# Forming the low weight parts on GpSimd instead of VectorE in a six-layer transformer

## The chip, the cores and the metric

The kernel runs on the 8 cores of one Trainium2 chip. The batch of 16 sequences is cut into 8 times 2, every core runs the same program on its own two sequences, and no core waits for another. The metric is the device time of the slowest core in microseconds (us). Engines are named as in the profile: TensorE (PE), VectorE (DVE), ScalarE (ACT), GpSimd (POOL) and SyncE (SP), which issues the DMA transfers.

## The reference

The reference is a gated delta-rule mixer followed by six transformer layers on `x` of 256 tokens by 128 features, for each sequence. What matters here is one attention layer:

```python
def attn_layer(x, Wqkv, qs, ksc, Wo):
    qkv = x @ Wqkv                       # 256 x 128 by 128 x 3072
    q, k, v = split into 16 heads of 64
    q, k = l2norm(q) * qs, l2norm(k) * ksc
    q = q * cos * scale + rotate_half(q) * sin * scale
    k = k * cos / scale + rotate_half(k) * sin / scale
    out = local_attention(q, k, v)       # windows of 32, each sees itself and the one before
    return out @ Wo
def ffn_layer(x, g, bln, W1, b1, W2, b2):
    xn = layernorm(x) * g + bln
    a, gate = split(xn @ W1 + b1)
    return a * gelu(gate) @ W2 + b2
x = attn_layer(x) + x;  x = ffn_layer(x) + x      # six times, own weights in each layer
```

## The kernel before, in words

After a front part (`delta_mixer`), the function `local_transformer` runs the six layers. A *unit* `u` is one sequence in one layer, so there are 12: units 0 and 1 are layer 0, units 2 and 3 layer 1, and so on. Each engine has a body that is written out once and run for k = 0 to 12 with `x` = unit k and `y` = unit k - 1, so that the end of one unit overlaps the beginning of the next. The order of the calls in each engine's body is the order of its work. Engines meet by semaphores alone (`need(engine, semaphore, count)`).

A unit's queries and keys come in eight chunks of 128 tokens by 512 features (`c` = 0 to 7), its values in four. A chunk goes through these steps:

- TensorE `query_key(x, c)` (line 1729) multiplies in a split form for accuracy: high part times high part, low times high, high times low. For the weights these are `w_hi` and `w_lo`, for the input `xs_hi` and `xs_lo`.
- VectorE `rotate(x, c)` (lines 1295 and 1301) makes two products with the rotation tables into `rot_a` and `rot_b`, of which there are two buffers each. So the rotation of chunk c waits until GpSimd has added chunk c - 2.
- ScalarE `square` and VectorE `sum_squares` (1309), `floors` and `polish` (1322 to 1326), with ScalarE's `roots` between, give the chunk's inverse norms `rn`, in three groups: chunks 0 to 3, 4 and 5, 6 and 7.
- GpSimd `add(x, c)` (870) adds the two products into `qk`, and `scale(x, c)` (880) multiplies by `rn`.
- TensorE `turn_qk(x, c)` (1770) turns the scaled chunk; `score` (1794, 1799) and what follows use it.

GpSimd also scales the probabilities by the reciprocal of their sums (`norm`, line 889, four times in a unit). Behind the attention of unit y come its output projection (`join_heads`, 1875), the layer norm (VectorE's `polish_norm`, TensorE's `spread`, 1900) and the feed-forward part (1914, `gelu` on ScalarE, `hidden` on VectorE at 1409, 1924). On VectorE the first `hidden` of unit y stands just ahead of `polish(x, 2)`, which gives the norms of chunks 6 and 7 of unit x. `polish_norm(y)` and `polish(x, 1)` stand behind `rotate(x, 7)`.

**Weights.** A layer's projection weights (128 by 3072, f32) are loaded into `stage` by SyncE. ScalarE's `high_weights` rounds a chunk of 512 columns to `w_hi` (`conv_hi` counts them), and `low_weights` (line 157, called a *formation* below) writes `w_lo` = `stage` - `w_hi` and counts it in `conv_lo`. There are six formations for a layer, n = 0 to 5; 0 to 3 hold queries and keys, 4 and 5 values. For layers 1 to 5 they are made while the second sequence of the layer before is at work: formations 0 to 3 in the body of an odd unit, 4 and 5 in the body after it. TensorE waits for `conv_lo` in the first unit of a layer, and SyncE waits for all six of a layer before it loads the next weights into `stage`. The rotation tables for the next layer (`next_rotation`, line 148) are made on GpSimd in the same odd units.

In the early units the rest of the mixer runs between these steps: its scan in unit 0, stream statistics in unit 1, its gate in units 1 to 4 (`gate_probs`, `mix`, `sum_mix` in unit 4).

Of the kernel before, what the change touches and what calls it, by code (L numbers as in the profile page):

```python
# [61 lines left out]
def need(eng, sem, value):  # L62

    if isinstance(value, int) and value <= 0:
        return
    eng.wait_ge(sem, value)
# [94 lines left out]
def weight_chunk(n):  # L161

    return (0, 2, 1, 3, 4, 5)[n]
# [518 lines left out]
def local_transformer(nc, state, ident, f, tail, m, a, v_d, base, out_d):  # L682
# [3 lines left out]
    with ExitStack() as stack:  # L686
# [68 lines left out]
        def pipeline(body):  # L755

            for k in range(UNITS_ALL + 1):
                body(Item(k), Item(k - 1))
# [9 lines left out]
        def group_of(c):  # L768
            return (0, 0, 0, 0, 1, 1, 2, 2)[c]
# [5 lines left out]
        def turns(x):  # L775

            return x.there and x.n == NSEQ - 1 and x.layer < DEPTH - 1
# [78 lines left out]
        @block.gpsimd  # L856
        def _(pool):
            def scale_rotation(layer):

                need(pool, S["loaded_wqkv"], layer * 32 + 32)  # L860
                need(pool, S["rotated"], (layer - 1) * NSEQ * 16)
                f.scale_rotation(nc.gpsimd, layer)

            def add(x, c):

                if not x.there:
                    return
                need(pool, S["rotated"], x.u * 16 + (2 * c + 2))
                need(pool, S["turned"], x.u * 8 + (c + 1 - QK_SLOTS))
                nc.gpsimd.tensor_tensor(qk[:, c % QK_SLOTS, :], rot_a[:, c % 2, :], rot_b[:, c % 2, :], ALU.add)\  # L870
                    .then_inc(S["added"], 1)

            def scale(x, c):

                if not x.there:
                    return
                need(pool, S["rn_steps"], (x.u * 3 + group_of(c) + 1) * POLISH)
                need(pool, S["added"], x.u * 8 + (c + 1))
                y = qk[:, c % QK_SLOTS, :].rearrange("p (h d) -> p h d", h=8)
                nc.gpsimd.tensor_tensor(y, y, rn[:, x.q, 8 * c:8 * c + 8].unsqueeze(2).to_broadcast([P, 8, DH]),  # L880
                                        ALU.mult).then_inc(S["scaled"], 1)

            def norm(x, k):

                if not x.there:
                    return
                need(pool, S["reciped"], x.u * 4 + (k + 1))
                y = pr[:, k % 2, :, :]
                nc.gpsimd.tensor_tensor(y, y, prec[:, k % 2, :].unsqueeze(2).to_broadcast([P, NPAIR, KEYS]),  # L889
                                        ALU.mult).then_inc(S["normed"], 1)  # L890

            def next_rotation(x):

                if turns(x):
                    scale_rotation(x.layer + 1)

            def centre_stream(x, i):

                if x.u != STATS:
                    return  # L900
                s = ORDER[i]
                pool.wait_ge(S["stream_mean"], i + 1)
                if i < 2:
                    pool.wait_ge(S["band_mm"], NBAND - BANDS_FRONT)
                need(pool, S["stream_squared"], i - 1)
                nc.gpsimd.tensor_tensor(tail.centred[i % 2], tail.streams[:, s, :, :],
                                        tail.sums[:, s, :].unsqueeze(2).to_broadcast([P, NB, D]), ALU.subtract)\
                    .then_inc(S["stream_centred"], 1)

            def mix(x, s):  # L910

                if x.u != MIX:
                    return
                pool.wait_ge(S["gate_steps"], GATE_STEPS)
                nc.gpsimd.tensor_tensor(tail.scaled[:, s * NB:(s + 1) * NB, :], tail.streams[:, s, :, :],
                                        tail.probs[:, :, s:s + 1].to_broadcast([P, NB, D]), ALU.mult).then_inc(S["mixed"], 1)

            def sum_mix(x):

                if x.u != MIX:  # L920
                    return
                pool.wait_ge(S["mixed"], 4)
                nc.gpsimd.tensor_tensor(tail.scaled[:, 0:2 * NB, :], tail.scaled[:, 0:2 * NB, :],
                                        tail.scaled[:, 2 * NB:4 * NB, :], ALU.add).then_inc(S["mixed"], 1)
                pool.wait_ge(S["mixed"], 5)
                nc.gpsimd.tensor_tensor(tail.mixed, tail.scaled[:, 0:NB, :], tail.scaled[:, NB:2 * NB, :], ALU.add)\
                    .then_inc(S["mixed"], 1)

            def body(x, y):
                norm(y, 1)  # L930
                norm(y, 2)
                add(x, 0)
                centre_stream(x, 0)
                norm(y, 3)
                add(x, 1)
                add(x, 2)
                mix(x, 0)
                mix(x, 1)
                centre_stream(x, 1)
                add(x, 3)  # L940
                centre_stream(x, 2)
                mix(x, 2)
                mix(x, 3)
                scale(x, 0)
                scale(x, 1)
                sum_mix(x)
                centre_stream(x, 3)
                add(x, 4)
                scale(x, 2)
                add(x, 5)  # L950
                scale(x, 3)
                scale(x, 4)
                next_rotation(x)
                scale(x, 5)
                add(x, 6)
                scale(x, 6)
                add(x, 7)
                scale(x, 7)
                norm(x, 0)

            f.zero_rooms(nc, (4, 5))
            pipeline(body)

        @block.scalar
# [300 lines left out]
        def _(dve):  # L1265
            def convert(layer, n):

                need(dve, S["conv_hi"], layer * 6 + n + 1)
                f.low_weights(nc.vector, weight_chunk(n))

            def next_weights(x, n):

                if turns(x):
                    convert(x.layer + 1, n)

            def low_half(x):

# [214 lines left out]
            def short_tap(x, k):  # L1492

                if x.u != STATS:
                    return
                out = tail.spare[:, :, :].rearrange("p (s n) d -> p s (n d)", s=GS)
                taken, tap = tail.vpad[:, :, SPAN - SHORT + 1 + k:SPAN - SHORT + 1 + k + L], tail.filt[:, k:k + 1]
                if k == 0:
                    nc.vector.tensor_scalar(out, taken, tap, None, ALU.mult).then_inc(S["short_steps"], 1)
                else:  # L1500
                    dve.wait_ge(S["short_steps"], k)
                    nc.vector.scalar_tensor_tensor(out, taken, tap, out, ALU.mult, ALU.add).then_inc(S["short_steps"], 1)

            def turn_short(x):

                if x.u != STATS:
                    return
                dve.wait_ge(S["short_steps"], SHORT)
                nc.vector.transpose(tail.streams[:, 0, :, :].rearrange("p b d -> p (b d)"),
                                    tail.spare[:, :, :].rearrange("p b d -> p (b d)")).then_inc(S["short_turned"], 1)  # L1510
# [95 lines left out]
            def turn_mix(x):  # L1606

                if x.u != MIX:
                    return
                dve.wait_ge(S["rms_steps"], NEWTON)  # L1610
                tail_step(nc.vector.tensor_tensor(tail.mixed, tail.mixed, tail.rms[:, :].unsqueeze(2).to_broadcast([P, NB, D]), ALU.mult))
                last_step()
                nc.vector.transpose(tail.turned, tail.mixed.rearrange("p b d -> p (b d)")).then_inc(S["mix_turned"], 1)
# [10 lines left out]
            def body(x, y):  # L1624
# [12 lines left out]
                first_weights(x, 5)  # L1637
                scan_u(x, 0)
                turn_mix(y)
                next_weights(y, 4)  # L1640
                short_tap(x, 1)
                top_stream(x, 0)
                top(y, 3)
# [14 lines left out]
                scan_step(x, 2)  # L1658
                scan_u(x, 3)
                rotate(x, 3)  # L1660
                next_weights(y, 5)
                turn_short(x)
                sum_stream(x, 2)
                sum_squares(x, 2)
# [34 lines left out]
                sum_squares(x, 7)  # L1699
                floors(x, 2)  # L1700
                turned_out(x, 4)
                next_weights(x, 0)
                next_weights(x, 1)
                norm_mix(x)
                hidden(y, 0)
                polish(x, 2)
# [7 lines left out]
                total(x, 0)  # L1714
                layer_out(y)
                out_add(y)
                next_weights(x, 2)
                top(x, 2)
                next_weights(x, 3)

            dve.wait_ge(S["loaded_const"], 48)
            pipeline(body)

        @block.tensor
# [521 lines left out]
```

## Time and profile before

| | before |
|---|---|
| median of 3 runs | 577.18 us (577.1 to 581.47) |
| profiled execution | 580.32 us, span of its slowest core 578.5 us |
| spans of the 8 cores | 568.2 to 578.5 us |
| TensorE matmul | 511.2 us busy, 88% of the span |
| VectorE | 431.7 us, 75%, 959 instructions |
| ScalarE | 384.3 us, 66% |
| GpSimd | 315.2 us, 54%, 297 instructions |
| granted TensorE clock of that core, mean | 0.946 of full speed |

The profile is of one execution on its slowest core, core 1. Busy shares are means over the whole span and say nothing of who waits for whom; that is read from the chain of waits and from the timelines. All places in time are microseconds from the first instruction of that core. GpSimd's spans are rough, so the distance from one start to the next is used where an exact step matters. The granted clock is 1.00 at TensorE's full 2.4 GHz and 0.50 at 1.2 GHz.

### The profile page before, as it was taken

To read this page: it belongs to the slowest core of one execution; us is meant where nothing else is said; L and a number is where in the kernel's file an instruction comes from. 1 tells how busy PE (TensorE), PEld (TensorE's weight loads), DVE (VectorE), ACT (ScalarE), POOL (GpSimd) and SP (SyncE) were. 2 spreads that over 40 slices of the span, in tenths; PEclk is the share of its full clock that TensorE was granted. 3 is DMA by queue.
4 is the path that set the end of the run, shared out by engine and by line. 5 is a ranking of instruction groups with operands and counts; after the bars stand their busy time and mean duration, and the time that the engine had idled before them with its cause. 6 is when DMAs were issued, how large, how long until landed. Compare 5 with 4: busy or idle time off the path is not lost.

```text
span 578.5 us, 16709 instructions; the slowest of 8 cores (568.2 to 578.5 us)
## 1 busy us (share of the span) xinstructions
PE 511.2 (88%) x6522; PEld 395.7 (68%) x6522; DVE 431.7 (75%) x959; ACT 384.3 (66%) x766; POOL 315.2 (54%) x297
## 2 busy tenths in 40 slices
PE   1976886897899999979999999999999999999965
PEld 1775654576686777666787777777778677777743
DVE  3495673898786877979879878799867998677612
ACT  2454152577778779648678776797677976877633
POOL 5162254385465666586556665675655757556400
PEclk9965886997999999989999999999999999999997
DMA  6952046222336434156334275331771422624300
GB/s 126 281 153 79 5 93 191 49 70 70 73 120 188 102 101 115 17 136 192 79 100 111 73 199 137 99 83 32 210 198 53 105 56 73 166 60 128 85 1 9
DMA packets 25373, 61.00 MB, mean 105 GB/s; under 512 B 3920, under 2 KB 7248, under 8 KB 24528
## 3 DMA queue, kind: packets, MB, share of 16 engines
q1 hardware_dynamic: 25296, 59.95, 38.7%
q8 instruction: 52, 0.85, 0.6%
q14 instruction: 25, 0.20, 0.1%
HBM read 47.09 MB, written 12.85 MB: 104 GB/s over the span
## 4 chain that ended last, share of the span: by engine, by line
PE 49%; POOL 20%; issue 14%; DVE 5%; ACT 1%; POOLq 0%; DVEq 0%; ACTq 0%
PE bank L1729 12%; POOL qk L870 9%; POOL qk L880 7%; PE bank L1848 7%; PE bank L1875 7%; PE bank L1799 4%; PE bank L1828 4%; PE bank L1770 3%; PE bank L1865 3%; PE bank L1914 2%; PE bank L1794 2%; PE bank L1809 1%; PE bank L1924 1%; POOL rot L148 1%; POOL pr L889 1%
## 5 line engine op out<-in xcount | busy, mean ns | idle before, releaser
L870 POOL TENSOR_TENSOR qk<-rot_a,rot_b 128x512 f32<-128x512 f32 x96 | 126.2, 1320 | 42.9 <-DVE rot_b L1301 27.5
L880 POOL TENSOR_TENSOR qk<-qk,rn 128x512 f32<-128x512 f32 x96 | 99.3, 1043 | 89.4 <-DVE rn L1326 87.4
L889 POOL TENSOR_TENSOR pr<-pr,prec 128x512 f32<-128x512 f32 x48 | 51.2, 1067 | 70.9 <-DVE prec L1360 70.9
L995 ACT ACTIVATE sq<-bank 128x512 f32<-128x512 f32 x96 | 57.9, 603 | 45.8 <-DVE rot_b L1301 45.4
L1729 PE MATMUL bank<-w_hi,xs_hi 128*128 128x512 f32 x144 | 70.0, 486 | 5.6 <-DVE w_lo L157 2.5
L1295 DVE TENSOR_TENSOR rot_a<-bank,rot 128x512 f32<-128x512 f32 x96 | 65.7, 684 | 10.3 <-PE bank L1729 8.7
L1770 PE MATMUL bank<-ident,qk 128*128 128x128 f32 x384 | 61.1, 283 | 7.2 <-POOL qk L880 3.7
L1770 PEld LDWEIGHTS bank<-ident,qk 128*128 128x128 f32 x384 | 46.0, 144 | 29.1 <-POOL qk L880 16.9
L1301 DVE TENSOR_TENSOR rot_b<-bank,rot 128x512 f32<-128x512 f32 x96 | 65.3, 680 | 0.0
L1309 DVE TENSOR_REDUCE ss<-sq 128x8 f32<-128x512 f32 x96 | 64.3, 675 | 1.2 <-ACT sq L995 0.5
L1015 ACT ACTIVATE kT<-bank 64x512 f32<-64x512 f32 x96 | 56.6, 589 | 7.4 <-PE bank L1770 6.3
L1729 PE MATMUL bank<-w_lo,xs_hi 128*128 128x512 f32 x144 | 59.6, 414 | 0.0
L1729 PE MATMUL bank<-w_hi,xs_lo 128*128 128x512 f32 x144 | 59.3, 412 | 0.0
L1848 PE MATMUL bank<-vw,pT 128*32 128x128 f32 x1536 | 51.9, 276 | 0.3
L1799 PE MATMUL bank<-kT,qT 128*32 128x128 f32 x1536 | 51.8, 277 | 0.0
L1799 PEld LDWEIGHTS bank<-kT,qT 128*32 128x32 f32 x1536 | 44.5, 112 | 4.7 <-issue 0.5
L1043 ACT ACTIVATE pT<-bank 128x512 f32<-128x512 f32 x48 | 29.1, 606 | 25.4 <-PE bank L1828 25.2
L1848 PEld LDWEIGHTS bank<-vw,pT 128*32 128x32 f32 x1536 | 39.0, 109 | 9.7 <-issue 6.6
L1875 PE MATMUL bank<-oT,wb 128*128 128x256 f32 x192 | 44.0, 383 | 0.7 <-ACT oT L1061 0.7
L1349 DVE TENSOR_REDUCE negmax<-bank 128x8 fp32r<-128x512 f32 x48 | 32.8, 684 | 14.3 <-PE bank L1799 13.8
L1034 ACT ACTIVATE pr<-bank 128x512 f32<-128x512 f32 x48 | 28.7, 597 | 19.9 <-PE bank L1809 19.6
L1875 PEld LDWEIGHTS bank<-oT,wb 128*128 128x128 f32 x192 | 36.9, 192 | 6.5 <-ACT oT L1061 0.9
(237 smaller groups left out, 1021.4 us busy)
## 6 DMA issues: line engine op xcount, KB each, us to landing
vw<-value_scratch SPq DMA_DIRECT2D x72, 256.0 KB, 5.0
value_scratch<-v SPq DMA_DIRECT2D x24, 512.0 KB, 3.3
stage<-in_wqkv SPq DMA_DIRECT2D x6, 1536.0 KB, 6.8
vw<-value_scratch SPq DMA_DIRECT2D x24, 192.0 KB, 4.3
wb<-in_wb_all SPq DMA_DIRECT2D x6, 576.0 KB, 6.7
wb<-in_wb_all SPq DMA_DIRECT2D x6, 512.0 KB, 4.5
pr<-in_band SPq DMA_DIRECT2D x2, 512.0 KB, 5.5
pT<-in_band SPq DMA_DIRECT2D x2, 512.0 KB, 6.4
```

Of the source, the lines that this page charges most:

```text
L870: nc.gpsimd.tensor_tensor(qk[:, c % QK_SLOTS, :], rot_a[:, c % 2, :], rot_b[:, c % 2, :], ALU.add)\
L880: nc.gpsimd.tensor_tensor(y, y, rn[:, x.q, 8 * c:8 * c + 8].unsqueeze(2).to_broadcast([P, 8, DH]), ALU.mult).then_inc(S["scaled"], 1)
L889: nc.gpsimd.tensor_tensor(y, y, prec[:, k % 2, :].unsqueeze(2).to_broadcast([P, NPAIR, KEYS]), ALU.mult).then_inc(S["normed"], 1)
L995: nc.scalar.activation(sq[:, c % 2, :], ps_proj[c % 2][:, :], ACT.Square).then_inc(S["squared"], 1)
L1295: nc.vector.tensor_tensor(rot_a[:, c % 2, :].rearrange("p (h d) -> p h d", h=8), ps_proj[c % 2][:, :].rearrange("p (h d) -> p h d", h=8), ...
L1301: nc.vector.tensor_tensor(rot_b[:, c % 2, :].rearrange("p (h a d) -> p h a d", h=8, a=2), swapped, sin, ALU.mult).then_inc(S["rotated"], 1)
L1309: nc.vector.tensor_reduce(ss[:, 8 * c:8 * c + 8], sq[:, c % 2, :].rearrange("p (h d) -> p h d", h=8), AX.X, ALU.add).then_inc(S["summed"], 1)
L1729: mm = nc.tensor.matmul(out[:, :], x[:, q, half * P:(half + 1) * P], w[:, cols:cols + CK], start=n == 0, stop=n == 2)
L1770: mm = nc.tensor.transpose(ps_turn[:, i * P:(i + 1) * P], qk[:, c % QK_SLOTS, i * P:(i + 1) * P], ident[:, :])
L1799: mm = nc.tensor.matmul(bank[w * WIN:(w + 1) * WIN, c * P:(c + 1) * P].rearrange("p (r n) -> p r n", r=2), qT[:, 4 * e + c, q0:q0 + WIN], ...
L1848: mm = nc.tensor.matmul(ps_o[w * WIN:(w + 1) * WIN, c * P:(c + 1) * P].rearrange("p (r d) -> p r d", r=2), pT[:, k % 2, c, w * WIN:(w + 1) ...
L1875: mm = nc.tensor.matmul(ps_c[:, 0:L], wo[:, c, :], oT[:, c, :], start=c == 0, stop=c == NPAIR - 1)
```

## The change

The call `next_weights` moves from VectorE's body to GpSimd's, where it waits for `conv_hi` and calls the same `low_weights` with GpSimd as its engine. Layer 0's formations stay on VectorE. Nothing else is changed: no shape, no buffer, no transfer.

```diff
@@ GpSimd
+            def next_weights(x, n):
+
+                if turns(x):
+                    need(pool, S["conv_hi"], (x.layer + 1) * 6 + n + 1)
+                    f.low_weights(nc.gpsimd, weight_chunk(n))
+
             def body(x, y):
                 norm(y, 1)
                 norm(y, 2)
                 add(x, 0)
                 centre_stream(x, 0)
                 norm(y, 3)
+                next_weights(y, 4)
                 add(x, 1)
+                next_weights(y, 5)
                 add(x, 2)
...
                 add(x, 4)
                 scale(x, 2)
+                next_weights(x, 0)
                 add(x, 5)
                 scale(x, 3)
                 scale(x, 4)
+                next_weights(x, 1)
                 next_rotation(x)
                 scale(x, 5)
                 add(x, 6)
                 scale(x, 6)
+                next_weights(x, 2)
                 add(x, 7)
+                next_weights(x, 3)
                 scale(x, 7)
                 norm(x, 0)
@@ VectorE
-            def next_weights(x, n):
-
-                if turns(x):
-                    convert(x.layer + 1, n)
...
                 turn_mix(y)
-                next_weights(y, 4)
                 short_tap(x, 1)
...
                 rotate(x, 3)
-                next_weights(y, 5)
                 turn_short(x)
...
                 turned_out(x, 4)
-                next_weights(x, 0)
-                next_weights(x, 1)
                 norm_mix(x)
                 hidden(y, 0)
...
                 out_add(y)
-                next_weights(x, 2)
                 top(x, 2)
-                next_weights(x, 3)
```

On GpSimd, in the second half of unit 9 (additions are line 870, scalings 880, the rotation tables 148), the order was:

```order
L870 TENSOR_TENSOR qk<-rot_a,rot_b 128x512
L880 TENSOR_TENSOR qk<-qk,rn 128x512
L870 TENSOR_TENSOR qk<-rot_a,rot_b 128x512
L880 TENSOR_TENSOR qk<-qk,rn 128x512 x2
L148 TENSOR_TENSOR rot<-rot_base,stage 128x256 x2
L880 TENSOR_TENSOR qk<-qk,rn 128x512
L870 TENSOR_TENSOR qk<-rot_a,rot_b 128x512
L880 TENSOR_TENSOR qk<-qk,rn 128x512
L870 TENSOR_TENSOR qk<-rot_a,rot_b 128x512
L880 TENSOR_TENSOR qk<-qk,rn 128x512
```

The same stretch now, from scaling 2 to scaling 7 (formations are line 157):

```order
L880 TENSOR_TENSOR qk<-qk,rn 128x512
L157 TENSOR_TENSOR w_lo<-stage,w_hi 128x512
L870 TENSOR_TENSOR qk<-rot_a,rot_b 128x512
L880 TENSOR_TENSOR qk<-qk,rn 128x512 x2
L157 TENSOR_TENSOR w_lo<-stage,w_hi 128x512
L148 TENSOR_TENSOR rot<-rot_base,stage 128x256 x2
L880 TENSOR_TENSOR qk<-qk,rn 128x512
L870 TENSOR_TENSOR qk<-rot_a,rot_b 128x512
L880 TENSOR_TENSOR qk<-qk,rn 128x512
L157 TENSOR_TENSOR w_lo<-stage,w_hi 128x512
L870 TENSOR_TENSOR qk<-rot_a,rot_b 128x512
L157 TENSOR_TENSOR w_lo<-stage,w_hi 128x512
```

A formation stands ahead of addition 5, one ahead of the rotation tables, one ahead of addition 7 and one between addition 7 and scaling 7.

On VectorE, in the same unit, the stretch that ends with the norms of chunks 6 and 7 was as follows (1309 and 1318 sum and floor the squares, 1397 copies a turned chunk, 1409 is the first gating product, 1326 ends the root):

```order
L1309 TENSOR_REDUCE ss<-sq 128x8
L1318 TENSOR_SCALAR ss<-ss 128x16
L1397 COPY qT<-bank 128x4x128
L157 TENSOR_TENSOR w_lo<-stage,w_hi 128x512 x2
L1409 SCALAR_TENSOR_TENSOR gate<-bank,par_all,gate 128x256
L1322 TENSOR_TENSOR rn_t<-rn 128x16
L1324 SCALAR_TENSOR_TENSOR rn_t<-rn_t,ss 128x16
L1326 SCALAR_TENSOR_TENSOR rn<-rn_t,rn 128x16
```

The formations 0 and 1 stood between the copy and the gating product, and that place is now empty.

## Rows read from the trace of the kernel before

**Rows 1.** The page, part 4: shares of the chain that ended last.
```profile
PE 49%; POOL 20%; issue 14%; DVE 5%; ACT 1%; POOLq 0%; DVEq 0%; ACTq 0%
```
**Rows 2.** Groups by line, shapes apart: count, busy us and mean ns, idle before.
```profile
L870 POOL TENSOR_TENSOR qk<-rot_a,rot_b 128x512 f32<-128x512 f32 x96 | 126.2, 1320 | 42.9 <-DVE rot_b L1301 27.5 <-PE bank L1770 14.1 <-DVE rot_a L1295 1.0
...
L157 DVE TENSOR_TENSOR w_lo<-stage,w_hi 128x512 fp32r<-128x512 f32 x36 | 36.8, 1037 | 0.2
```
**Rows 3.** Timeline of GpSimd in unit 9: start, us, instruction, idle before and releaser.
```profile
451.32 1.29 POOL L870 TENSOR_TENSOR qk<-rot_a,rot_b 128x512 f32<-128x512 f32 x1
452.56 1.05 POOL L880 TENSOR_TENSOR qk<-qk,rn 128x512 f32<-128x512 f32 x1
455.04 1.04 POOL L880 TENSOR_TENSOR qk<-qk,rn 128x512 f32<-128x512 f32 x1 [1.43 <-DVE rn L1326]
456.04 1.42 POOL L148 TENSOR_TENSOR rot<-rot_base,stage 128x256 f32<-128x256 f32 x2
...
458.42 1.72 POOL L870 TENSOR_TENSOR qk<-rot_a,rot_b 128x512 f32<-128x512 f32 x1
461.66 1.04 POOL L880 TENSOR_TENSOR qk<-qk,rn 128x512 f32<-128x512 f32 x1 [1.52 <-DVE rn L1326]
462.66 1.27 POOL L870 TENSOR_TENSOR qk<-rot_a,rot_b 128x512 f32<-128x512 f32 x1
464.08 1.04 POOL L880 TENSOR_TENSOR qk<-qk,rn 128x512 f32<-128x512 f32 x1
```
**Rows 4.** Timeline of TensorE at the turn of chunk 7, units 1, 3, 9.
```profile
151.27 0.66 PE L1770 MATMUL bank<-ident,qk 128*128 128x128 f32 x4 [0.20 <-POOL qk L880]
...
230.40 0.63 PE L1770 MATMUL bank<-ident,qk 128*128 128x128 f32 x4 [0.19 <-POOL qk L880]
...
465.17 0.66 PE L1770 MATMUL bank<-ident,qk 128*128 128x128 f32 x4 [0.24 <-POOL qk L880]
```
**Rows 5.** Timeline of VectorE in unit 9, rotation 7 to root 2.
```profile
452.71 0.69 DVE L1295 TENSOR_TENSOR rot_a<-bank,rot 128x512 f32<-128x512 f32 x1
...
457.44 3.24 DVE L157 TENSOR_TENSOR w_lo<-stage,w_hi 128x512 fp32r<-128x512 f32 x2
460.61 0.47 DVE L1409 SCALAR_TENSOR_TENSOR gate<-bank,par_all,gate 128x256 f32<-128x256 f32 x1
...
461.41 0.17 DVE L1326 SCALAR_TENSOR_TENSOR rn<-rn_t,rn 128x16 f32<-128x16 f32 x1
```
**Rows 6.** Timeline of ScalarE in unit 9, the three gelus of unit 8.
```profile
458.94 1.21 ACT L1116 ACTIVATE gate<-bank,par_all 128x256 f32<-128x256 f32 x3
```
**Rows 7.** Timeline of VectorE in unit 1, the rotation of chunk 7.
```profile
135.73 0.68 DVE L1295 TENSOR_TENSOR rot_a<-bank,rot 128x512 f32<-128x512 f32 x1
```
**Rows 8.** Timeline of TensorE in unit 3, the mixer's gate ahead of the spread.
```profile
217.72 1.88 PE L2036 MATMUL bank<-g_shared,g_w2x 128*128 128x512 f32 x4
...
219.87 0.61 PE L1900 MATMUL bank<-ident,rstd 128*128 128x128 f32 x4
```
**Rows 9.** Timeline of VectorE in unit 10, formation 4 and the rotation of chunk 3.
```profile
469.44 1.53 DVE L157 TENSOR_TENSOR w_lo<-stage,w_hi 128x512 fp32r<-128x512 f32 x1
...
478.24 0.69 DVE L1295 TENSOR_TENSOR rot_a<-bank,rot 128x512 f32<-128x512 f32 x1 [0.27 <-PE bank L1729]
```
**Rows 10.** Timeline of GpSimd in unit 10, additions 1 and 2.
```profile
476.70 2.53 POOL L870 TENSOR_TENSOR qk<-rot_a,rot_b 128x512 f32<-128x512 f32 x2
```
**Rows 11.** Timeline of TensorE in unit 4, the second value product.
```profile
249.78 0.48 PE L1729 MATMUL bank<-w_hi,xs_hi 128*128 128x512 f32 x1 [2.49 <-DVE w_lo L157]
```
**Rows 12.** Stretches of unit 4: us, busy PE PEld DVE ACT POOL, clock, DMA, GB/s.
```profile
247.30:249.70 2.40, 0.00 (x0) 0.00 (x0) 2.40 (x5) 0.97 (x3) 2.40 (x3) 1.00 0.00 0
251.10:254.50 3.40, 3.40 (x10) 2.64 (x9) 2.78 (x7) 1.20 (x4) 2.82 (x4) 0.50 0.92 264
```

## The prediction

> **What bounds the kernel now.** I read the page first, then the chain of waits, then the merged timeline of each engine around the places that the diff names. The page's chain of the work that ended last gives TensorE 49% of the span and GpSimd 20%, VectorE only 5% [rows 1]: an edit that frees VectorE has little to win by itself, and one that loads GpSimd is judged by where in GpSimd's queue the load falls, not by GpSimd's 54% busy share.
>
> The timeline tells where GpSimd sets the end. I follow unit 9, the second sequence of layer 4, which forms layer 5's weights. From the first additions after the attention output projection to the last scaling, TensorE takes its query/key chunks from GpSimd as they come: add, scale, add, scale, back to back [rows 3]. The last scaling (chunk 7) ends at 465.12, and TensorE's turn of that chunk starts at 465.17, after 0.24 us idle put down to GpSimd; units 1 and 3 show the same wait, 0.20 and 0.19 us [rows 4]. From there TensorE runs without a gap to the next unit's output projection. So in a unit that forms weights, whatever makes the scaling of chunk 7 later makes the rest of the kernel later, with almost no slack.
>
> **What the change costs, part by part.** Thirty formations move (six for each of layers 1 to 5); layer 0's six stay.
>
> *Price of one on GpSimd.* The trace has none there. The nearest row is the addition of two plain f32 tensors of 128x512: a span of 1.28 to 1.29, and 1.24 from its start to the start of what follows (451.32 to 452.56) [rows 3]. The ends: 1.00, the same step for a scaling, whose second operand is a short broadcast (455.04 to 456.04), and 1.72, an addition beside a formation on VectorE (458.42) [rows 3]. A formation reads two plain tensors, as the addition does, so I take 1.24 and keep both ends.
>
> *Formations 2 and 3 (the tail).* They come after scaling 6 and after addition 7, so both lie between scaling 6 and scaling 7. Today scaling 7 starts 2.42 after scaling 6 (461.66, 462.66, 464.08): 1.00 for the scaling and 1.42 for the addition, of which 0.18 beyond the usual 1.24 is a wait for its own result [rows 3]. That wait is covered once formation 3 stands behind the addition. New distance: 1.00 + 3 x 1.24 = 4.72, so **2.30 later in each of five units, 11.50 in all**. Behind scaling 7 stand the first scaling of probabilities on GpSimd and TensorE's turn of chunk 7 with all that follows it; nothing of this is cover.
>
> *Formation 0 (the head).* It stands between scaling 2 and addition 5, so that addition ends at 453.85 instead of 452.61 [rows 3]. VectorE's rotation of chunk 7 reuses the buffers that this addition reads, and it starts at 452.71 [rows 5]. With a hand-over of 0.05 (as from 465.12 to 465.17 [rows 3, 4]) it starts at 453.90, 1.19 later. Queued behind it on VectorE are the polishing of the layer norm's root and of the chunk norms, hence the spread, the feed-forward products, the gelus, the first gating product and, behind that, the root that releases scaling 6. Against this stands what VectorE no longer does: its two formations end at 460.68, and the gating product starts at 460.61 although the last gelu ended at 458.94 + 1.21 = 460.15 [rows 5, 6]; gone, it starts 0.05 after the gelu, 0.41 earlier. Net **0.78 in units 5, 7 and 9, 2.34 in all**. In unit 1 the rotation of chunk 7 starts at 135.73 behind statistics on VectorE [rows 7], long after addition 5, and in unit 3 TensorE's four products of 1.88 from 217.72 stand before the spread at 219.87 anyway [rows 8]; there I put nothing, and name those as the cover. If the cover fails, each costs 1.19.
>
> *Formation 1.* It goes between scaling 4 and the two products for the rotation tables. GpSimd then idles 1.52 before scaling 6, and addition 6 loses the 0.44 by which it is above 1.28 [rows 3]: 0. What hides it is the feed-forward work between.
>
> *Formations 4 and 5 (next unit).* They come before additions 1 and 2. VectorE's formation 4 took 1.53, from 469.44, ahead of everything that leads to these additions [rows 9]; without it GpSimd's third and fourth scaling of probabilities come about that much earlier, which pays formation 4's 1.24. The rotation of chunk 3 waits for addition 1 (the first of the pair at 476.70) but starts at 478.24 for TensorE's sake, 0.25 after it [rows 9, 10]. Formation 5 delays additions 2 and 3, whose readers come microseconds later: 0. If the lead is lost, about 1.0 in each of five units. In unit 4 there is a gain: TensorE idles 2.49 until 249.78, waiting for VectorE's formation 5 [rows 11]. With VectorE ahead by part of formation 4's time, I take 1.0 back, between 0.4 and 1.5.
>
> *Queues.* No DMA is issued by a moved instruction. SyncE's load of the next layer's weights waits for all six formations; the sixth comes out at nearly the same place in the unit, and the load has a whole unit to land: 0. On GpSimd each formation now waits for ScalarE's high part; ScalarE's order puts each of these copies ahead of the place that GpSimd's order gives the formation: 0.
>
> *The sum.* 11.50 + 2.34 - 1.0 = **12.8 us**. The profiled execution took 580.32 (span 578.5 and 1.8 around it); it would take 593.2. It lies 3.1 above the median of the three runs, 577.18, so the median after would be **590.0**. At a price of 1.00 the sum is 5 x 1.82 + 3 x 0.54 - 1.0 = 9.7 (586.9), at 1.72 it is 5 x 3.26 + 3 x 1.26 - 1.0 = 19.1 (596.3).
>
> *The clock.* I put it at nothing net. After TensorE's idle stretch of 2.4 us in unit 4 the granted clock was 0.50 for 3.4 us [rows 12], which is 1.7 us of TensorE's time. That stretch shrinks with the wait for the formation; the one before the turn of chunk 7 grows from 0.20 to 2.50 in unit 1 (0.20 + 2.30), so that one drop may go and one come. In units 5, 7 and 9 it comes to 0.24 + 2.30 at most [rows 4], and to less where the score products ahead of it move too, as in unit 3.
>
> **Rivals.**
> 1. *The clock falls at every turn of chunk 7.* For it: the new waits are near the idle 2.4 us that a drop followed [rows 12]. Against: four of the five should be shorter. 5 x 1.7 = 8.5 on top: 598.5. Chance 0.15.
> 2. *Only the tail counts.* If the feed-forward chain has slack that I don't see, formation 0 is hidden and VectorE's lead is paid out in full: 11.50 - 1.5, or 7.6 at the price of 1.00: 584.8 to 587.2. Chance 0.10.
> 3. *Not slower: the collisions go away.* VectorE's 36 formations took 1.04 in the mean [rows 2], while a rotation, of the same size, takes 0.69 [rows 5]; and GpSimd's additions average 1.32 where 1.28 is the plain one, 96 of them: 126.2 - 122.9 = 3.3 [rows 2, 3]. If these blocked additions, and not the order of the queue, set the end, and if the moved work falls into GpSimd's idle time, then 3.3, 1.0 (unit 4) and 3 x 0.41 come off: 571.6. It decides from the point at which GpSimd's idle time lies behind scaling 6; the rows show it before scaling 6 [rows 3]. Chance 0.05, with most of its gain unlikely even then. The Trainium skill, "SBUF — State Buffer", section "Who interferes with whom", says that a VectorE instruction with two SBUF inputs and a GpSimd instruction that reads SBUF cannot run together, and the second to issue waits for the first. The trace agrees on the collision: the pair of formations at 457.44 took 3.24, and the addition beside it 1.72 [rows 3, 5].
> 4. *The change doesn't do what it says*, since GpSimd waits for ScalarE's high part: then the formation's turn comes before the copy. One microsecond of that in each of the five tails gives 590.0 + 5 = 595. Chance 0.03.
>
> The forecast itself has 0.67, with 587 to 596.5 as its own range.
>
> **How the numbers follow.** Rival 2's low end and rival 1 bound the range: 585 to 598.5 leaves out rival 3 and the ends of the others, about 0.15. About 1% (5.8 us) is what a measurement can tell from no change. Slower by over 1% means over 583.0: forecast, rivals 1, 2 and 4, less a little: 0.93. Rival 3 splits into within 1% (above 571.4, nearly all of it), and I add a little for errors shared by all the terms: 0.05 within, 0.02 faster.
>
> **What would show it.** In the profile after, line 157 stands on GpSimd 30 times at about 1.28, and on VectorE 6 times. In units 1, 3, 5, 7 and 9 scaling 7 starts 4.7 after scaling 6, and TensorE's idle time before the turn of chunk 7, put down to GpSimd, is about 2 us or more. In units 5, 7 and 9 the rotation of chunk 7 starts right after addition 5, a good microsecond later than now within its unit. Units 2, 6, 8 and 10 are as long as now. I am wrong if scaling 7 comes late but the unit does not get longer, if a formation costs far from 1.24, or if the granted clock drops in the turns.

## The result and the profile after

The changed kernel took 594.68 us (median of 4 runs, 591.86 to 600.21), the kernel before 577.59 us in the same comparison (4 runs): a ratio of **1.029, 95% interval 1.020 to 1.038**, so it is slower by 17.1 us. The forecast was 590.0. The profiled execution took 591.86 us (span 590.1), where 593.2 was forecast. Some executions, of the kernel before too, take longer with the cores of a die at a lower granted clock; ratios and intervals leave them out, the medians beside them don't.

The page of the changed kernel: part 1 (busy time, share, instructions), part 4 (the chain that ended last, by engine and by line), and two groups of part 5.

```profile
PE 510.6 (87%) x6522; PEld 393.8 (67%) x6522; DVE 409.1 (69%) x929; ACT 385.4 (65%) x766; POOL 348.1 (59%) x327
...
PE 45%; POOL 23%; issue 14%; DVE 7%; ACT 2%; POOLq 0%; DVEq 0%; ACTq 0%
...
L870 POOL TENSOR_TENSOR qk<-rot_a,rot_b 128x512 f32<-128x512 f32 x96 | 122.6, 1282 | 42.0 <-DVE rot_b L1308 27.5
...
L1771 PE MATMUL bank<-ident,qk 128*128 128x128 f32 x384 | 61.5, 284 | 22.1 <-POOL qk L880 19.4
```

GpSimd's share of the chain rose from 20% to 23% [rows 1]. TensorE's query/key turns, at 61.5 us of work, now stand behind 22.1 us of idle time, 19.4 of it put down to GpSimd's scaling. In the kernel before it was this:

```profile
L1770 PE MATMUL bank<-ident,qk 128*128 128x128 f32 x384 | 61.1, 283 | 7.2 <-POOL qk L880 3.7
```

The additions average 1.28 us instead of 1.32 [rows 2]: the collisions that they had with VectorE's formations did go away, and the kernel is slower all the same.

The same groups by line, shapes kept apart (count, busy us and mean ns, idle before), for the formation:

```profile
L157 POOL TENSOR_TENSOR w_lo<-stage,w_hi 128x512 fp32r<-128x512 f32 x30 | 38.3, 1276 | 0.0
...
L157 DVE TENSOR_TENSOR w_lo<-stage,w_hi 128x512 fp32r<-128x512 f32 x6 | 3.9, 678 | 0.0
```

And GpSimd's timeline in unit 9 of the changed kernel (start, us, instruction, idle before and its releaser), from formation 0 to scaling 7, to be read beside [rows 3]:

```profile
459.99 1.29 POOL L157 TENSOR_TENSOR w_lo<-stage,w_hi 128x512 fp32r<-128x512 f32 x1
461.24 1.28 POOL L870 TENSOR_TENSOR qk<-rot_a,rot_b 128x512 f32<-128x512 f32 x1
...
464.96 1.04 POOL L880 TENSOR_TENSOR qk<-qk,rn 128x512 f32<-128x512 f32 x1 [1.43 <-DVE rn L1333]
465.96 1.27 POOL L157 TENSOR_TENSOR w_lo<-stage,w_hi 128x512 fp32r<-128x512 f32 x1
...
471.48 1.04 POOL L880 TENSOR_TENSOR qk<-qk,rn 128x512 f32<-128x512 f32 x1 [0.64 <-DVE rn L1333]
472.48 1.27 POOL L157 TENSOR_TENSOR w_lo<-stage,w_hi 128x512 fp32r<-128x512 f32 x1
473.71 1.27 POOL L870 TENSOR_TENSOR qk<-rot_a,rot_b 128x512 f32<-128x512 f32 x1
474.94 1.26 POOL L157 TENSOR_TENSOR w_lo<-stage,w_hi 128x512 fp32r<-128x512 f32 x1
476.16 1.03 POOL L880 TENSOR_TENSOR qk<-qk,rn 128x512 f32<-128x512 f32 x1
```

From scaling 6 (471.48) to scaling 7 (476.16) it is 4.68 us, where it was 2.42. A formation moves what follows by 1.22 to 1.25 us (474.94 to 476.16, 459.99 to 461.24).

**How the runs are compared.** I follow the starts of scalings 0, 2, 4, 6 and 7 of every unit and note by how much later than in the kernel before each comes, from one to the next; I call that a *step*. From unit 2 on (unit 3 where the early clock differs, see the experiments), most steps agree between the cores of a kernel, and between chips, within about 0.03 us; larger differences mostly stand where a fall of the clock lies in or just ahead of them.

On core 5, the slowest, the last scaling comes 16.9 us later against unit 1's first one than on core 1 of the kernel before: 11.4 from scaling 7 (five steps of 2.27), 3.45 from scalings 4 and 6 of units 5, 7 and 9 (three of 1.15), 0.08 from those of unit 3, -0.90 at the start of unit 4, 0.36 in unit 6, 3.04 at the starts of units 2 and 8 where the clock fell, and -0.5 in unit 1. The last stems from the core compared: from scaling 2 to scaling 4 it took 8.30 us, five other cores of the kernel before 7.63, and core 5 now 7.62. What stands ahead of unit 1 differs from core to core: its first scaling starts at 114.4 to 125.1 us on the cores of the kernel before, at 125.1 on core 1, and at 120.3 on core 5 now. That is 4.8 us in favour of the change, which is why the two profiled executions lie only 11.5 us apart.

The turns of chunk 7 in units 1, 3, 5, 7 and 9 on TensorE, core 5 of the changed kernel, beside [rows 4]:

```profile
148.28 1.11 PE L1771 MATMUL bank<-ident,qk 128*128 128x128 f32 x4 [2.47 <-POOL qk L880]
...
231.14 0.66 PE L1771 MATMUL bank<-ident,qk 128*128 128x128 f32 x4 [2.28 <-POOL qk L880]
...
316.90 0.66 PE L1771 MATMUL bank<-ident,qk 128*128 128x128 f32 x4 [1.77 <-POOL qk L880]
...
396.64 0.66 PE L1771 MATMUL bank<-ident,qk 128*128 128x128 f32 x4 [2.30 <-POOL qk L880]
...
477.25 0.66 PE L1771 MATMUL bank<-ident,qk 128*128 128x128 f32 x4 [2.28 <-POOL qk L880]
```

Waits of 0.19 to 0.25 us, and none in unit 5, have become 1.77 to 2.47. After some of them the granted clock falls. Two stretches, behind the turns of units 7 and 9 (us, busy time of PE, PEld, DVE, ACT, POOL, the granted clock, DMA):

```profile
397.30:400.70 3.40, 3.40 (x44) 2.29 (x48) 1.08 (x2) 1.28 (x3) 0.29 (x1) 0.50 0.02 5
...
477.50:480.90 3.40, 3.40 (x81) 2.49 (x79) 1.65 (x4) 2.08 (x4) 0.70 (x1) 1.00 0.02 5
```

At 0.50 (1.2 GHz) TensorE does 44 matmuls in 3.4 us, at 1.00 (2.4 GHz) 81; the next unit's first scaling then comes 1.56 us later in the first case and 0.00 in the second. Over the eight cores and five units there are 19 such falls in 40 turns, each beginning between 0.2 us ahead of the turn's start and 1.5 us behind it: 6 of 8 cores in unit 1, 5 in unit 3, none in unit 5, 7 in unit 7, 1 in unit 9.

### The profile page after: what moved, and what is told of

It reads as the page before. It is cut to its first block, busy times and chain, and to the rows that moved or that the text cites. A ratio compares the mean times of both kernels' runs of the same rounds, so it can differ in the third digit from the quotient of the medians.

```text
span 590.1 us, 16709 instructions; the slowest of 8 cores (584.0 to 590.1 us)
## 1 busy us (share of the span) xinstructions
PE 510.6 (87%) x6522; PEld 393.8 (67%) x6522; DVE 409.1 (69%) x929; ACT 385.4 (65%) x766; POOL 348.1 (59%) x327
## 4 chain that ended last, share of the span: by engine, by line
PE 45%; POOL 23%; issue 14%; DVE 7%; ACT 2%; POOLq 0%; DVEq 0%; ACTq 0%
PE bank L1730 11%; POOL qk L870 9%; POOL qk L880 7%; PE bank L1849 6%; PE bank L1876 6%; PE bank L1800 5%; POOL w_lo L157 4%; PE bank L1829 3%; PE bank L1771 3%; PE bank L1866 3%; PE bank L1795 2%; PE bank L1915 2%; PE bank L1810 1%; DVE rot_b L1308 1%; POOL rot L148 1%
## 5 line engine op out<-in xcount | busy, mean ns | idle before, releaser
L870 POOL TENSOR_TENSOR qk<-rot_a,rot_b 128x512 f32<-128x512 f32 x96 | 122.6, 1282 | 42.0 <-DVE rot_b L1308 27.5
L1771 PE MATMUL bank<-ident,qk 128*128 128x128 f32 x384 | 61.5, 284 | 22.1 <-POOL qk L880 19.4
L1730 PE MATMUL bank<-w_lo,xs_hi 128*128 128x512 f32 x144 | 58.4, 406 | 0.0
L1800 PE MATMUL bank<-kT,qT 128*32 128x128 f32 x1536 | 53.9, 285 | 0.0
```

Source lines behind the costliest of these rows:

```text
L1730: mm = nc.tensor.matmul(out[:, :], x[:, q, half * P:(half + 1) * P], w[:, cols:cols + CK], start=n == 0, stop=n == 2)
L1771: mm = nc.tensor.transpose(ps_turn[:, i * P:(i + 1) * P], qk[:, c % QK_SLOTS, i * P:(i + 1) * P], ident[:, :])
L1800: mm = nc.tensor.matmul(bank[w * WIN:(w + 1) * WIN, c * P:(c + 1) * P].rearrange("p (r n) -> p r n", r=2), qT[:, 4 * e + c, q0:q0 + WIN], ...
```

## The experiments

Each kernel ran beside the kernel before on the same chip. The latter took 586 us where the first four kernels ran, and the last; 577 us where the other three ran. On the two slower chips the granted clock of most cores is mostly 0.81 up to some 184 us, so steps are read from unit 3 on there, or on cores without that stretch.

**The tail back on VectorE.** A set tells which formations stand on GpSimd; the others get their old place on VectorE.

```
+ON_POOL = (0, 1, 4, 5)
-                if turns(x):
+                if turns(x) and n in ON_POOL:
```

The edit also lets each engine wait, where the series passes from one to the other, for the formation before; no such wait shows in this run or the next.

> Formations 2 and 3 go back to VectorE's old places; 0, 1, 4 and 5 stay on GpSimd as in the change. Theory (the place in GpSimd's order sets the cost: 2.27 us a unit came from the two formations between scaling 6 and scaling 7): scaling 7 comes on time again in all five odd units, the waits of some 2.3 us ahead of the turn of chunk 7 go, and with them the stretches at granted clock 0.50 that followed them. Left are the head's 1.15 us in units 5, 7 and 9, 0.1 in unit 3, 0.4 in unit 6 and -0.9 in unit 4: 3.0 us, so about 580.5 us, ratio 1.004 to 1.007. Rival (GpSimd's load as such costs, in whatever place: 17 us for 30 formations): two thirds of it stay, about 589 us, ratio 1.02.

Measured: 593.64 us beside 586.37, ratio 1.011 (1.003 to 1.020). GpSimd's timeline in unit 9, scaling 6, addition 7, scaling 7 (start, us, instruction):

```profile
455.47 1.04 POOL L881 TENSOR_TENSOR qk<-qk,rn 128x512 f32<-128x512 f32 x1 [0.66 <-DVE rn L1343]
456.47 1.27 POOL L871 TENSOR_TENSOR qk<-rot_a,rot_b 128x512 f32<-128x512 f32 x1
457.88 1.04 POOL L881 TENSOR_TENSOR qk<-qk,rn 128x512 f32<-128x512 f32 x1
```

The distance is 2.41 again in all five units, and no clock falls in any turn of chunk 7 from unit 3 on. Head steps: 1.13 to 1.17 us in units 5, 7 and 9, 0.08 in unit 3. On core 3, the one with the shortest span, the steps from unit 3 on sum to 3.7 us, or 1.006, where the theory put it. (Its unit 2 begins 1.18 later. The clock had fallen ahead of unit 1's turn of chunk 7, and core 7 of the kernel before has the same step, 20.63 us where its other cores have 19.4.) The measured ratio lies above the expected one, and its interval holds 1.006 and reaches the rival's 1.02, so the steps decide: the two thirds that the rival names would have to be somewhere in them. Unit 4 gave nothing back here.

**The tail alone.** The same edit with the other set.

```
+ON_POOL = (2, 3)
```

> Only formations 2 and 3 are on GpSimd, in the change's places; 0, 1, 4 and 5 are back on VectorE. Theory: scaling 7 comes 2.27 us later in each odd unit, 11.4 us in all, and the head's steps are gone (0 in units 5, 7 and 9). The wait ahead of the turn of chunk 7 is then some 2.4 us in all five units, because no late chunk ahead of it shortens it, and the granted clock falls to 0.50 after between two and five of them, at 1.55 us each: 577.6 + 11.4 + 3.1 to 7.8 = 592 to 597 us. If the clock's falls cost nothing net, 589. Rival (load as such): one third of 17 us, about 583.5 us.

Measured: 604.97 us beside 586.37; no interval was to be had. The profiled execution took 595.87, 9.5 us above the median of the kernel before, where 14.5 to 19.2 were expected; of one execution that decides little, and the steps are read instead. Steps: 2.26 to 2.28 at scaling 7 in every odd unit, 0.00 at scalings 4 and 6 in units 5, 7 and 9. The turns of units 5 and 7 on TensorE, core 0:

```profile
319.88 0.66 PE L1787 MATMUL bank<-ident,qk 128*128 128x128 f32 x4 [2.04 <-POOL qk L881]
...
397.82 0.68 PE L1787 MATMUL bank<-ident,qk 128*128 128x128 f32 x4 [2.51 <-POOL qk L881]
```

and the stretch behind the latter:

```profile
398.30:401.70 3.40, 3.40 (x42) 2.19 (x40) 0.83 (x2) 1.18 (x2) 0.47 (x1) 0.50 0.10 21
```

The wait is 2.37 in unit 3 and 2.50 to 2.52 in units 7 and 9, but 2.04 in unit 5, where some 2.4 had been expected too. In units 3 to 9 the clock falls in 12 of 32 turns, at 1.4 to 1.6 us each in units 5, 7 and 9. So these waits, with nothing else of the change, bring the falls back; the kernel before and the other seven experiments, in which formations 2 and 3 stand elsewhere, have none in their 32 turns each. The tail is confirmed at 11.4 us plus falls.

**All six in idle places of GpSimd.** Against the change:

```
                 norm(y, 1)
+                next_weights(y, 3)
...
                 scale(x, 1)
+                next_weights(x, 0)
...
                 norm(x, 0)
+                next_weights(x, 1)
+                next_weights(x, 2)
```

and the four calls of the change between scaling 2 and scaling 7 are gone.

> All six formations stay on GpSimd, but in other places of its order, where it waits anyway: 0 behind scaling 1, 1 and 2 behind the unit's last normalization step 0, 3 behind the next unit's step 1; 4 and 5 as in the change. Theory (place): no scaling comes later, no wait ahead of the turn of chunk 7 and no new stretch at clock 0.50: 575.5 to 578 us, ratio 0.996 to 1.001, with VectorE's former lead of 0.3 us in units 5, 7 and 9 as the only gain beside unit 4. Rival (load as such, or the port that both engines use): 17 us as in the change, 594 us, ratio 1.03.

Measured: 585.26 us beside 586.37, ratio **0.999 (0.996 to 1.001)**. GpSimd's timeline in unit 9, from scaling 6 on, core 7:

```profile
451.66 1.04 POOL L880 TENSOR_TENSOR qk<-qk,rn 128x512 f32<-128x512 f32 x1 [1.66 <-DVE rn L1333]
452.66 1.27 POOL L870 TENSOR_TENSOR qk<-rot_a,rot_b 128x512 f32<-128x512 f32 x1
454.08 1.04 POOL L880 TENSOR_TENSOR qk<-qk,rn 128x512 f32<-128x512 f32 x1
...
456.15 2.51 POOL L157 TENSOR_TENSOR w_lo<-stage,w_hi 128x512 fp32r<-128x512 f32 x2
```

From scaling 6 to scaling 7 it is 2.42 us, as in the kernel before, and no wait ahead of a turn of chunk 7 exceeds 0.21 us. The same 30 formations on the same engine cost nothing: it is the place in GpSimd's order, and the 17 us of the rival aren't there. Scaling 6 comes 0.31 earlier in units 5, 7 and 9 (VectorE's lead) and unit 4 begins 0.47 earlier on most cores. Two steps that the expectation didn't have eat most of that up: some 0.45 in unit 1, where formation 0 stands ahead of a centring and addition 4 (scaling 2 comes 0.66 later, scaling 4 gets 0.22 back), and 0.5 net in unit 6.

**Formations cut short on VectorE.** The kernel before, with 8 columns instead of 512 in each formation of layers 1 to 5:

```
+                    first = weight_chunk(n) * CK
+                    cols = slice(first, first + 8)
```

> The order of the kernel before, but each formation of layers 1 to 5 on VectorE takes 8 columns instead of a whole chunk: the rest of these layers' low parts is left out. It bounds what VectorE can gain by being rid of the formations, with nothing added on GpSimd. Theory (VectorE's formations lie beside other work but for 0.3 us in units 5, 7 and 9 and up to 0.9 in unit 4): 575.5 to 577 us, ratio 0.996 to 0.999. Rival (VectorE bounds the path in the odd units, so its six formations of some 0.6 us a layer come off the time): 17 us less, 560 us, ratio 0.97.

Measured: 583.50 us beside 586.37, ratio 0.996 (0.993 to 0.999). Freeing VectorE, with nothing added on GpSimd, is worth 2.4 us: 0.31 in units 5, 7 and 9 and 1.65 at the start of unit 4, where at most 0.9 was expected, less 0.2 in unit 6. TensorE's wait in unit 4 shrinks, but to 2.09 us, and another engine ends it, with ScalarE's square of chunk 3:

```profile
237.37 0.50 PE L1733 MATMUL bank<-w_hi,xs_hi 128*128 128x512 f32 x1 [2.09 <-ACT sq L995]
```

**Formation 0 alone in the change's place, formation 1 alone.** Each is the kernel with all six in idle places, with one call put back where the change has it. The edit of the first kernel, then that of the second:

```
-                next_weights(x, 0)
                 sum_mix(x)
...
+                next_weights(x, 0)
                 add(x, 5)
```

```
+                next_weights(x, 1)
                 next_rotation(x)
...
                 norm(x, 0)
-                next_weights(x, 1)
```

> All six formations on GpSimd in the idle places of the earlier run, but formation 0 where the change has it, ahead of addition 5. It tells apart what made the head cost 1.15 us in units 5, 7 and 9 instead of 0.78. Theory A (formation 1 beside VectorE's floor made the other 0.2): without formation 1 there the floor of the third group takes some 0.3 us, and scaling 6 comes 1.24 - 0.31 = 0.93 us later than in the kernel before in units 5, 7 and 9. Theory B (the late rotation 7 alone costs it, formation 1 nothing): 1.15 us as in the change, whatever the floor does.

> All six formations on GpSimd in the idle places, but formation 1 where the change has it, ahead of the next rotation. Theory A (formation 1 stretches VectorE's floor and so the roots and the gelus behind it): the floor of the third group takes some 0.8 us, and scaling 6 in units 5, 7 and 9 comes 0.0 to 0.2 us earlier than in the kernel before, not the 0.31 that the run with all six in idle places had. Theory B (formation 1 costs nothing): 0.31 earlier, as there.

Measured, one execution each: 578.27 and 580.54 us beside 576.64. With formation 0 alone scaling 4 comes 1.24 us later and 0.43 is given back by scaling 6: **0.81** in each of units 5, 7 and 9. With formation 1 alone scaling 6 comes **0.09** earlier instead of 0.31. VectorE's floor of the third group in unit 9, first with formation 0 alone (start, us, instruction):

```profile
448.77 0.28 DVE L1325 TENSOR_SCALAR ss<-ss 128x16 f32<-128x16 f32 x1
```

then with formation 1 alone, and GpSimd's formation 1 in the same run:

```profile
444.42 0.83 DVE L1325 TENSOR_SCALAR ss<-ss 128x16 f32<-128x16 f32 x1
...
443.94 1.27 POOL L157 TENSOR_TENSOR w_lo<-stage,w_hi 128x512 fp32r<-128x512 f32 x1
```

The floor ends at 445.25, 0.04 after the formation (445.21). Theory A holds in both, though 0.81 is 0.12 below its number for the first; theory B would have had 1.15 and 0.31.

**Four in idle places, two on VectorE.** Formations 1 to 3 as in the kernel with all six idle, and formation 0 between addition 6 and scaling 6:

```
+ON_POOL = (0, 1, 2, 3)
...
                 add(x, 6)
+                next_weights(x, 0)
                 scale(x, 6)
...
+                    if n > 0 and n - 1 in ON_POOL:
+                        need(dve, S["conv_lo"], (x.layer + 1) * 6 + n)
```

The last two lines let VectorE wait, before it forms 4, for formation 3.

> Formations 0 to 3 on GpSimd in idle places (0 between addition 6 and scaling 6, 1 and 2 behind normalization step 0, 3 behind step 1 of the next unit), 4 and 5 on VectorE's old places. Theory (place): VectorE's lead of 0.31 us in units 5, 7 and 9 is gained, and nothing is lost in units 1 to 5, since formation 0 no longer stands ahead of unit 1's centring and 4 and 5 don't push additions 1 and 2 of unit 4: 0.9 us less than the kernel before, ratio 0.9975 to 1.000, at most a fifth of a per cent. If it is the number of instructions on GpSimd that costs 0.3 to 0.7 us in unit 6, unit 6 keeps 0.3 to 0.7 of it. Rival (load as such): two thirds of 17 us, ratio 1.02.

Measured: 582.32 us beside 576.64, ratio **1.009 (1.006 to 1.013)**: the expectation missed. Every even unit begins 0.9 to 1.2 us later on most cores. VectorE's waits in that run (us in total, times, longest us):

```profile
DVE w_lo L158 <- POOL w_lo L158: 10.9, 5, 2.2
```

Formation 4 stands on VectorE ahead of work that the next unit needs, and the one counter of all formations makes it wait for formation 3, which GpSimd now does late. I had called places idle on GpSimd alone, and had made another engine wait there. Of the parts that were meant to be tested, units 5, 7 and 9 gained 0.2 us, not 0.31; unit 1 lost nothing up to scaling 7, and unit 6 is without its 0.63.

**Six in idle places, cut short.** The kernel with all six idle, 8 columns in each formation:

```
+                    cols = slice(first, first + 8)
```

> The six formations in the idle places of GpSimd's order, each 8 columns wide: the rest of the low parts of layers 1 to 5 is left out. The number of instructions on GpSimd is that of the change, their work is almost nothing. It is for unit 6, where every run with all six on GpSimd came to scalings 2 and 4 some 0.63 us later, and no run with four or two of them. Theory C (what delays unit 6 is the number of GpSimd's instructions, not their time): the steps of 0.28 and 0.35 us at scalings 2 and 4 of unit 6 stay. Theory D (it is the time that the formations take on GpSimd): they go to 0.1 us or less. In units 4, 5, 7 and 9 both expect what the run with the formations cut short on VectorE had: 1.6 us earlier in unit 4 and 0.3 us in each of the others.

Measured: 583.59 us in its profiled execution beside 586.56. GpSimd in unit 6, scalings 0 and 1, addition 4, scaling 2:

```profile
328.49 2.04 POOL L880 TENSOR_TENSOR qk<-qk,rn 128x512 f32<-128x512 f32 x2 [2.59 <-DVE rn L1336]
332.39 1.27 POOL L870 TENSOR_TENSOR qk<-rot_a,rot_b 128x512 f32<-128x512 f32 x1 [1.85 <-PE bank L1774]
333.62 1.04 POOL L880 TENSOR_TENSOR qk<-qk,rn 128x512 f32<-128x512 f32 x1
```

and with four formations of full width (the run before this one):

```profile
325.03 2.05 POOL L881 TENSOR_TENSOR qk<-qk,rn 128x512 f32<-128x512 f32 x2 [2.21 <-DVE rn L1343]
328.64 1.28 POOL L871 TENSOR_TENSOR qk<-rot_a,rot_b 128x512 f32<-128x512 f32 x1 [1.56 <-PE bank L1787]
```

From scaling 0 to addition 4 it is 3.90 us against 3.61. The steps of 0.28 and 0.35 stay although the work is gone, which refutes theory D. Theory C is left, but the five kernels with these steps all have the same six formations on GpSimd, so their number was not varied apart from which they are; the cause is open (below). Units 5, 7 and 9 gained 0.3 as expected, and unit 4 begins 2.3 us earlier, not 1.6.

## Why the prediction was right or wrong

- **The bound: right.** It named the order of GpSimd's queue ahead of scaling 7 as what sets the end. The same formations elsewhere in that order: 0.999.
- **The price: right.** 1.24 taken, 1.22 to 1.25 measured.
- **The tail: right.** 2.30 a unit forecast, 2.27 in each of five, 11.4 against 11.50.
- **Formation 0: right in size, in part by luck.** 0.78 forecast, 0.81 measured with it alone, but two of its parts were off and cancel. VectorE's lead is 0.31, not 0.41, since the gating product starts 0.14 after the last gelu, not 0.05; and behind the late rotation the chain from scaling 4 to the gelus is 0.13 shorter, 3.77 against 3.90, which the forecast didn't have. Unit 1 and unit 3, put at nothing: 0.08 in unit 3, where 1.24 was given back by 1.15 as the cover named there does; nothing to be seen in unit 1.
- **Formation 1 at 0: wrong.** Its cover is on GpSimd, but its harm is on VectorE. It makes the head 1.15 instead of 0.81, 1.0 us in all. In the changed kernel the floor takes 0.83 us and ends 0.03 after the formation (467.23), and ScalarE has the roots, then a table load, then the gelus behind it. VectorE, unit 9, core 5, rotation of chunk 7 and the floor:

```profile
462.63 0.69 DVE L1302 TENSOR_TENSOR rot_a<-bank,rot 128x512 f32<-128x512 f32 x1 [1.31 <-POOL qk L870]
...
466.43 0.83 DVE L1325 TENSOR_SCALAR ss<-ss 128x16 f32<-128x16 f32 x1
```

  and ScalarE behind it:

```profile
467.30 0.21 ACT L1097 ACTIVATE ss_log<-ss 128x16 f32<-128x16 f32 x1 [0.24 <-DVE ss L1325]
467.54 0.21 ACT L1099 ACTIVATE rn<-ss_log 128x16 f32<-128x16 f32 x1
467.78 1.28 ACT L1114 ACT_TABLE_LOAD   x1
469.07 1.20 ACT L1128 ACTIVATE gate<-bank,par_all 128x256 f32<-128x256 f32 x3
```

  The gelus follow scaling 4 by 4.11 us (464.96 to 469.07), against 3.77 with formation 0 alone. The Trainium skill, "SBUF — State Buffer", section "Who interferes with whom", lists the tensor-scalar operation among those that can take the pair of ports that VectorE shares with GpSimd, with the other engine blocked for the whole instruction; the trace agrees, as the floor ends right behind the formation, after 0.83 us where it takes 0.28 with formation 1 elsewhere.
- **Unit 4 at -1.0: right in size, wrong as to the wait.** The second value product on TensorE comes 0.9 earlier against the last scaling of unit 3, but TensorE's wait ahead of it did not shrink:

```profile
249.74 0.51 PE L1730 MATMUL bank<-w_hi,xs_hi 128*128 128x512 f32 x1 [2.88 <-ACT sq L1007]
```

  It is 2.88 instead of 2.49 [rows 11]. Counted from the turn of chunk 7 in unit 3 [rows 4], TensorE gets there 1.17 earlier (15.72 against 16.89), since VectorE has no formation 4, and waits 0.39 longer. What ends the wait is ScalarE's square of chunk 3, which follows VectorE's rotation of that chunk. VectorE comes late to it without having been idle: two short products of the mixer's gate, 0.27 and 0.22 us in the kernel before, now meet GpSimd's additions 1 and 2, which formations 4 and 5 have moved. VectorE's two products, core 5, then the two additions:

```profile
243.56 1.23 DVE L1600 TENSOR_TENSOR g_probs<-g_probs,g_peak 128x64 f32<-128x64 f32 x1
...
246.60 0.66 DVE L1600 TENSOR_TENSOR g_probs<-g_probs,g_peak 128x64 f32<-128x64 f32 x1
...
243.41 1.29 POOL L870 TENSOR_TENSOR qk<-rot_a,rot_b 128x512 f32<-128x512 f32 x1
...
245.91 1.27 POOL L870 TENSOR_TENSOR qk<-rot_a,rot_b 128x512 f32<-128x512 f32 x1
```

  Each product ends 0.08 to 0.09 us behind the addition beside it. TensorE's wait stays, and so does the drop of the clock in unit 4, on every core.
- **The clock, "nothing net": wrong, the largest miss.** The drop in unit 4 stayed, and 19 falls came in 40 turns. One costs some 1.55 us behind units 1, 7 and 9, and 1.3 in the mean behind unit 3: 3.5 us a core in the mean, 3.0 on the slowest. Rival 1 put it at every turn, 8.5 us; some two fifths of that came. I had argued that waits shorter than 2.4 us in units 3, 7 and 9 might be spared; those of 2.28 to 2.31 were followed by a fall on 5, 7 and 1 of 8 cores, those of 1.77 in unit 5 on none.
- **Unit 6, "as long as now": wrong by 0.36.** The time that the formations take is not the cause, as the run with six cut short shows; what is, stays open.
- Rivals 2, 3 and 4 are refuted: the head is paid, the collisions' end shows in the additions (1.28) and no gain follows from it, and GpSimd waits for ScalarE's high part nowhere.

The sum: 12.8 forecast, and 1.0 for formation 1, 3.0 for the clock on the slowest core and 0.4 for unit 6 make 17.2; the medians lie 17.1 apart. The interval of the ratio stands for some 12 to 22 us, so that this agrees to 0.1 is in part chance. That the profiled execution came within 1.3 us of its forecast is luck: the 4.8 us ahead of unit 1 hid the terms that the forecast lacks.

## What to carry to other kernels

An instruction that moves to another engine costs what its place in that engine's order costs: here 30 formations made the kernel 17 us slower in one set of places and cost nothing in another. Look for the idle time after the last thing that others wait for, and check each place from both sides: what the moved instruction delays behind it, and, between VectorE and GpSimd, which short instruction on the other engine falls beside it. A new wait on TensorE of 2 us and more is to be priced with and without a fall of the clock behind it (here falls followed 19 of 31 waits of 2.28 to 2.48 us), and a series split over two engines under one counter makes each wait for the other.

## What the runs showed of the hardware

- What a VectorE floor of 128x16 takes depends on the GpSimd instruction that it meets. Over all cores of all ten kernels, 24 floors met none and took 0.17 to 0.18 us; 1896 began while one ran, and none of them ended before it did, most 0.03 to 0.04 us after it. Beside formation 1, which had begun 0.47 to 0.48 earlier, that makes 0.83 us; the 0.28 shown above are such a wait too, for the first of the products for the next rotation.
- The same wait of 2.28 to 2.31 us ahead of the same turn was followed by a fall of the granted clock to 0.50 on 7 of 8 cores in unit 7 and on 1 of 8 in unit 9. What differs between the two I have not tried.
- Unit 6 is 0.63 us longer from scaling 0 to scaling 4 in all five kernels with 30 formations more on GpSimd, also where there is next to no work in them, and not with 10 or 20 more. Another step, -0.29 at scaling 7 of unit 6, shows in all runs but the one that keeps the instruction counts of the kernel before. The page has two queues for instructions (52 and 25 packets). I found no packet of theirs beside the delay, so the cause is open. The Trainium skill, "Runtime: NRT & Kernel Launch", section "Instruction fetch mechanics", says that an engine's instructions are fetched in blocks by its own queue and that this is mostly hidden; no run here shows whether it is that.
